# A recommendation tower: ten picked tables instead of six, per-sample products on strips, pairs regrouped by transfers

## The diff under test

The loop and the superblocks go; all 16 tiles of 128 samples are unrolled. Sixteen tables are gathered and ten are picked. A pick covers a block of two to four tiles (up to 512 samples), staggered by `STARTS`, and its result waits in `hotT`, a ring of four tiles, until `stage` copies it into `embT`. `embT` holds one tile, `featP` and `workP` have three banks each. Each sample has its own Gram matmul of 32 columns of weights by 26 columns, and four consecutive ones write to the four 32-partition strips. The pairs are put into the layout that the first layer wants by 36 transfers SBUF to SBUF for a chunk of two tiles (the last two tiles are chunks of their own). The bottom vectors come already transposed. The split of a table into a high and a low part goes by way of PSUM.

```diff
-HOT = [4, 2, 9, 21, 22, 24]
-GATHERED_TOO = [0, 1]
+STARTS = [[0, 4, 8, 12], [0, 2, 6, 10, 14], [0, 3, 7, 11, 14], [0, 2, 5, 9, 13]]
+HOT = [9, 2, 21, 4, 22, 7, 8, 24, 12, 13]
+KIND = [0, 0, 1, 1, 2, 2, 2, 3, 3, 3]
...
+GROUP = 4
+NGROUP = NCOLD // GROUP
+RING = 4
+LOADED = [1, 3, 5, 0, 2, 6, 8, 4, 7, 9]
+RAW_AT = ["E0", "E1", "E2", "W2", "H1", "GR", "W1", "W2", "H1", "GR"]
...
+CHUNKS = [[2 * c, 2 * c + 1] for c in range(7)] + [[14], [15]]
...
+        def window(t):
+            picks = [("pick", p, 0) for p in range(NPICK) if PICKS[p][1] == t + 1]
+            steps = []
+            tower = tower_steps(t)
+            if t % 2 == 0:
+                steps = picks + tower
+            else:
+                while picks or tower:
+                    steps += picks[:1] + tower[:1]
+                    picks, tower = picks[1:], tower[1:]
+            mixed = []
+            for g in range(NGROUP):
+                mixed += [("turn", t, g)] + steps[g:g + 1]
+            return mixed + steps[NGROUP:] + [("gram", t, 0), ("gram", t, 1)]
+
+        def prologue():
+            steps = []
+            for p in range(NHOT):
+                steps.append(("pick", p, 0))
+                if p % 2 == 1 and p // 2 < NGROUP:
+                    steps.append(("turn", 0, p // 2))
+            return steps + [("gram", 0, 0), ("gram", 0, 1)]
...
+            def regroup(c):
+                tiles = CHUNKS[c]
+                n = G * len(tiles)
+                for u in range(2):
+                    wait_work_copied(sp, ("gram", tiles[-1], u))
+                if c > 0:
+                    sp.wait_ge(work_full, WORK[("hidden1", c - 1, 1)] + 1)
+                for kt, rects in enumerate(PACK):
+                    for r in rects:
+                        j0, nj, ni = RECTS[r]
+                        at = PLACE[r][1]
+                        for q in range(Q):
+                            sp.dma_start(zT[at:at + ni * nj, kt, q * n:(q + 1) * n],
+                                         gram[32 * q:32 * q + ni, j0 - 1:j0 - 1 + nj, 0:n]).then_inc(z_in, 16)
...
-            with pool.Fori(0, NSB) as s:
-                for r in range(ROWS):
...
+            for t in range(NT):
+                for g in range(NGROUP):
+                    if t >= 2:
+                        pool.wait_ge(feat_full, FEAT[("turn", t - 2, g)] + 1)
+                    for f in range(GROUP * g, GROUP * (g + 1)):
                         nc.gpsimd.indirect_dma_start(
-                            rows[:, r, k + 1, :], None, tables[t],
-                            bass.IndirectOffsetOnAxis(ap=idx_cur[:, r, k:k + 1], axis=0),
-                        ).then_inc(rows_in[r][(k + 1) // 4], 16)
+                            rows[:, t % 2, f, :], None, tables[COLD[f]],
+                            bass.IndirectOffsetOnAxis(ap=idx_all[:, t, f:f + 1], axis=0),
+                        ).then_inc(rows_in[t % 2][g], 16)
...
+            def make_onehot(p):
+                n, _, tiles = PICKS[p]
+                cols = len(tiles) * P
+                dve.wait_ge(spread_done, p + 1)
+                for k, (lo, hi) in enumerate(PARTS[p]):
+                    j = CHUNK.index((p, k))
+                    if j >= 3:
+                        wait_onehot_used(dve, j - 3)
+                    nc.vector.tensor_tensor(
+                        onehot[:, j % 3, 0:hi - lo, 0:cols],
+                        idsP[0:HP, p % 2, 0:cols].unsqueeze(1).to_broadcast([HP, hi - lo, cols]),
+                        rowid[CUT[n]][:, lo:hi].unsqueeze(2).to_broadcast([HP, hi - lo, cols]),
+                        ALU.is_equal).then_inc(onehot_ready, 1)
...
+            def stage(t):
+                c = CHUNK_OF[t]
+                m = len(CHUNKS[c])
...
+                if t > 0:
+                    act.wait_ge(work_full, WORK[("gram", t - 1, 1)] + 1)
+                at = t % RING * P
+                for a in range(0, NHOT, 4):
+                    b = min(a + 4, NHOT)
+                    nc.scalar.copy(embT[:, :, 1 + NCOLD + a:1 + NCOLD + b],
+                                   hotT[:, a:b, at:at + P].rearrange("p f b -> p b f"))
...
+            def pick(p):
...
+                for k, (lo, hi) in enumerate(PARTS[p]):
+                    j = CHUNK.index((p, k))
+                    pe.wait_ge(onehot_ready, j + 1)
+                    for c in range(lo, hi):
+                        columns = onehot[:, j % 3, c - lo, 0:len(tiles) * P]
+                        nc.tensor.matmul(acc, hot_hi[n][:, c, :], columns, start=c == 0, stop=False)
+                        last = nc.tensor.matmul(acc, hot_lo[n][:, c, :], columns, start=False, stop=c == CUT[n] - 1)
...
-                for m in range(GU):
-                    at = (GU * u + m) * Q
-                    last = nc.tensor.matmul(gramP[0:GRAM_ROWS, b, m * Q * NJ:(m + 1) * Q * NJ],
-                                            embT[:, r % 2, at:at + Q, :].rearrange("p b f -> p (b f)")[:, 0:GRAM_ROWS],
-                                            embT[:, r % 2, at:at + Q, 1:NF], start=True, stop=True)
...
+                for m in range(G // 2):
                     for q in range(Q):
...
+                        b = G * q + (G // 2) * u + m
+                        last = nc.tensor.matmul(workP[32 * q:32 * q + 32, work_at(step), m * NJ:(m + 1) * NJ],
+                                                embT[:, b, :], embT[:, b, 1:NF], start=True, stop=True)
```

More of the change, by code:

```diff
@@ L45 @@
[L45 to L49, removed]
+H1, H2 = 512, 256
+NT = BATCH // P
+Q = 4
+G = P // Q
+FP = 32
+HP = 125
+STARTS = [[0, 4, 8, 12], [0, 2, 6, 10, 14], [0, 3, 7, 11, 14], [0, 2, 5, 9, 13]]
+HOT = [9, 2, 21, 4, 22, 7, 8, 24, 12, 13]
+KIND = [0, 0, 1, 1, 2, 2, 2, 3, 3, 3]
+NHOT = len(HOT)
+CUT = [TABLE_ROWS[t] // HP for t in HOT]
+COLD = [t for t in range(TABLES) if t not in HOT]
@@ new lines, with blocks @@
+NCOLD = len(COLD)
+ORDER = [0] + [t + 1 for t in COLD] + [t + 1 for t in HOT]
+GROUP = 4
[3 more added lines that the diff above has]
+RAW_AT = ["E0", "E1", "E2", "W2", "H1", "GR", "W1", "W2", "H1", "GR"]
+def blocks():
+    out = []
+    for n in range(NHOT):
+        starts = STARTS[KIND[n]]
+        for s, e in zip(starts, starts[1:] + [NT]):
+            tiles = sorted(range(s, e), key=lambda t: t % RING)
+            out.append((n, s, tiles))
+    return out
@@ new lines @@
+FIRST = [(n, s, tiles) for n, s, tiles in blocks() if s == 0]
+FIRST.sort(key=lambda b: LOADED.index(b[0]))
+LATER = sorted([b for b in blocks() if b[1] > 0], key=lambda b: b[1])
+PICKS = FIRST + LATER
+NPICK = len(PICKS)
+CHUNKS = [[2 * c, 2 * c + 1] for c in range(7)] + [[14], [15]]
+CHUNK_OF = {t: c for c, tiles in enumerate(CHUNKS) for t in tiles}
+CN = 2 * P
+RECTS = [(1 + 3 * m, min(3, NF - 1 - 3 * m), min(3 * m + 3, NF - 1)) for m in range((NJ + 2) // 3)]
+PACK = [[7, 5], [6, 4, 1], [8, 3, 2, 0]]
@@ L52, in w1_rows @@
+PLACE = {}
+KROWS = []
+for kt, rects in enumerate(PACK):
+    at = 0
+    for r in rects:
+        PLACE[r] = (kt, at)
+        at += RECTS[r][1] * RECTS[r][2]
+    KROWS.append(at)
 def w1_rows():
@@ L131, in dlrm_tower @@
         consts_ready = sem("consts_ready")
[L132 to L136, removed]
+        hi_ready = sem("hi_ready")
+        hi_shown = sem("hi_shown")
+        lo_ready = sem("lo_ready")
+        rows_in = [[sem(f"rows_in_{s}_{g}") for g in range(NGROUP)] for s in range(2)]
@@ L137, in dlrm_tower @@
+        spread_done = sem("spread_done")
         onehot_ready = sem("onehot_ready")
         onehot_used = sem("onehot_used")
[L139 to L164, removed]
-            return steps
@@ L167, in matrices, with tower_steps @@
-        def matrices(h):
-            groups = [("rows", 2 * h + 1, g) for g in range(len(FGROUPS[h]))]
+        feat_full = sem("feat_full")
+        feat_free = sem("feat_free")
+        emb_staged = sem("emb_staged")
+        work_full = sem("work_full")
+        work_act = sem("work_act")
+        work_dve = sem("work_dve")
+        z_in = sem("z_in")
+        y_stored = [sem(f"y_stored_{b}") for b in range(2)]
+        def tower_steps(t):
+            steps = []
+            for c, tiles in enumerate(CHUNKS):
+                if len(tiles) == 2 and t == tiles[-1] + 1:
+                    steps += [("hidden1", c, 0)]
+                if len(tiles) == 2 and t == tiles[-1] + 2:
+                    steps += [("hidden1", c, 1), ("hidden2", c, 0), ("y", c, 0)]
+                if len(tiles) == 1 and t == tiles[0] + 1:
+                    steps += [("hidden1", c, 0), ("hidden1", c, 1), ("hidden2", c, 0), ("y", c, 0)]
+            return steps
@@ L181, in dlrm_tower @@
[L181 to L203, removed]
@@ new lines, in prologue @@
+        def prologue():
[5 more added lines that the diff above has]
+            return steps + [("gram", 0, 0), ("gram", 0, 1)]
+        STEPS = prologue() + [x for t in range(1, NT) for x in window(t)] + tower_steps(NT)
```

(252 more changed lines are left out.)

396 lines of the change are left out of this document (131 added, 265 removed).

## What the kernel has to compute

```python
e = jnp.stack([tbl_0[ids[:, 0]], ..., tbl_25[ids[:, 25]]], axis=1)      # 2048 x 26 x 128
all_emb = jnp.concatenate([bottom_output[:, None, :], e], axis=1)      # 2048 x 27 x 128
gram = jnp.einsum('bfd,bgd->bfg', all_emb, all_emb)
z = gram[:, _TRIU_I, _TRIU_J]                                           # 2048 x 351
h = jnp.concatenate([z, r_bottom_output], axis=1)
h = jnp.maximum(h @ W_top1 + b_top1, 0.0)                               # 479 -> 512
h = jnp.maximum(h @ W_top2 + b_top2, 0.0)                               # 512 -> 256
y = h @ W_top3                                                          # 256 -> 1
```

## Baseline

| | before |
|---|---|
| time, median of 3 runs | 452.11 us |
| the profiled execution: span | 448.5 us |
| TensorE matmul busy | 381.0 us (85%) |
| TensorE weight load busy | 354.8 us (79%) |
| VectorE busy | 191.2 us (43%) |
| ScalarE busy | 187.8 us (42%) |
| GpSimd busy | 313.7 us (70%) |
| mean granted TensorE clock | 0.943 |
| DMA traffic | 27.93 MB, 17,189 packets |

### Its profile

One profiled execution on the slowest core, in us unless ns is written; L12 is line 12 of the kernel. 1 busy time (PEld: TensorE's weight loads), 2 busy tenths in 40 slices (PEclk: granted clock), 3 DMA queues, 4 the chain that ended last, 5 costly groups with the idle time before them and its releaser, 6 DMA issues.

```text
span 448.5 us, 7790 instructions
## 1 busy us (share of the span) xinstructions
PE 381.0 (85%) x2748; PEld 354.8 (79%) x2748; DVE 191.2 (43%) x357; ACT 187.8 (42%) x663; POOL 313.7 (70%) x336
## 2 busy tenths in 40 slices
PE   1434999995999979995999979995999979996787
PEld 0434899984999879984999879985999879986775
DVE  6552657233571527224472437315373336410221
ACT  1223484345452554335542454426442354426331
POOL 4877777777777777777777777777777777777200
PEclk9976999997999989998899989999799989999799
DMA  5442622222222222222222212212222222222000
GB/s 108 155 158 86 186 73 54 53 60 53 61 54 53 60 58 52 53 52 58 57 54 51 58 52 57 53 51 58 59 53 53 53 53 55 54 53 54 23 1 0
DMA packets 17189, 27.93 MB, mean 62 GB/s; under 512 B 8082, under 2 KB 10650, under 8 KB 17172
## 3 DMA queue, kind: packets, MB, share of 16 engines
q0 software_dynamic: 10496, 21.52, 18.9%
q1 hardware_dynamic: 6676, 6.18, 4.5%
HBM read 27.67 MB, written 0.01 MB: 62 GB/s over the span
## 4 chain that ended last, share of the span: by engine, by line
POOL 68%; issue 23%; PE 5%; DMA 1%; ACT 1%; POOLq 0%; DVE 0%; DVEq 0%
POOL rows L265 68%; PE gramP L531 2%; PE postP L576 1%; DMA idx_all<-ids 1%; PE postP L583 1%; DMA rows<-table,idx_cur 1%; PE postP L572 0%; PE featP L517 0%; PE postP L554 0%; ACT zrow L271 0%; POOLq L72 0%; PE postP L589 0%; PE postP L563 0%; ACT zT L271 0%; ACT idx_cur L411 0%
## 5 line engine op out<-in xcount | busy, mean ns | idle before, releaser
L265 POOL DMA_INDIRECT rows<-table,idx_cur x328 | 312.8, 954 | 103.6 <-issue 99.6
L531 PE MATMUL gramP<-embT 128*122 128x104 f32 x1024 | 129.9, 284 | 0.7
L363 DVE TENSOR_TENSOR onehot<-idsP,rowid 125x1024 fp32r<-125x1024 f32 (+1 forms) x88 | 110.0, 1292 | 47.0 <-PE featP L504 25.7
L531 PEld LDWEIGHTS gramP<-embT 128*122 128x122 f32 x1024 | 125.0, 200 | 4.1 <-ACT gram L271 2.8
L503 PE MATMUL featP<-onehot,hot_hi 125*128 125x256 f32 x376 | 100.7, 304 | 10.1 <-DVE hot_lo L339 7.9
L271 ACT COPY gram<-gramP 32x104 f32<-32x104 f32 x320 | 75.3, 235 | 48.7 <-PE gramP L531 45.7
L504 PE MATMUL featP<-onehot,hot_lo 125*128 125x256 f32 x376 | 95.6, 290 | 0.0
L517 PE MATMUL featP<-ident,rows 128*128 128x128 f32 x344 | 57.4, 289 | 44.0 <-DMA rows<-table,idx_cur 29.8
L271 DVE COPY gram<-gramP 32x104 f32<-32x104 f32 x192 | 51.4, 268 | 94.5 <-PE gramP L531 93.2
L503 PEld LDWEIGHTS featP<-onehot,hot_hi 125*128 125x128 f32 x376 | 74.9, 199 | 11.6 <-issue 9.9
L437 ACT COPY embT<-featP 128x512 f32<-128x512 f32 x96 | 53.0, 557 | 66.6 <-PE featP L517 65.9
(11 more groups left out here) (32 smaller groups left out, 141.3 us busy)
## 6 DMA issues: line engine op xcount, KB each, us to landing
rows<-table,idx_cur POOLq DMA_INDIRECT x328, 2.5
rows<-table SPq DMA_DIRECT2D x4, 500.0 KB
rows<-table SPq DMA_DIRECT2D x2, 625.0 KB
rows<-bottom SPq DMA_DIRECT2D x16, 64.0 KB, 1.8
w_sb<-w SPq DMA_DIRECT2D x1, 1024.0 KB
w_sb<-w SPq DMA_DIRECT2D x1, 512.0 KB
idx_all<-ids SPq DMA_DIRECT2D x1, 168.0 KB, 3.7
y<-yrow SPq DMA_DIRECT2D x8, 1.0 KB
```

Of the source, the lines that this page charges most:

```text
L265: nc.gpsimd.indirect_dma_start(rows[:, r, k + 1, :], None, tables[t], bass.IndirectOffsetOnAxis(ap=idx_cur[:, r, k:k + 1], axis=0),).then_ ...
L363: nc.vector.tensor_tensor(onehot[:, at % 2, k, 0:m, :], idsP[0:HP, b, at % 2, :].unsqueeze(1).to_broadcast([HP, m, HALF]), rowid[CUT[n]][: ...
L531: last = nc.tensor.matmul(gramP[0:GRAM_ROWS, b, m * Q * NJ:(m + 1) * Q * NJ], embT[:, r % 2, at:at + Q, :].rearrange("p b f -> p (b f)")[: ...
```

## Measured

Change in run time: +45.1%.

The kernel with the change takes 654.33 us (median of 4 runs, 652.98 to 658.18) against 451.31 us for the kernel before (4 runs, 450.39 to 452.41): a ratio of 1.451 with a 95% interval of 1.445 to 1.457. The profiled execution has a span of 651.2 us.

What follows compares the result with a forecast made beforehand. The prediction took TensorE, at about 370 us, to become the bound in place of GpSimd's gathers. Start 55 us, TensorE's remainder (370 - 28 - 5) and 20 us for the last regrouping gave 412 us, range 370 to 460.

Steps and rivals of the forecast that it cites:

- The regrouping is hidden except in the last chunk, where 20 us are allowed: Pair transfers before the first layer: 36 per chunk, hidden behind other work except in the last chunk, allowed 20 us.
- The gathers leave a floor near 362 us: GpSimd: 256 gathers at 1.257 us each are 322 us; about 10 us ahead and 30 us behind give the floor.
- TensorE's sum is about 370 us, and it becomes the bound: TensorE's work: picks at most 177 us, turns 28, tower about 100, spreads some 10, Gram products 55; about 370 us.
- The Gram products cost 0.013 us an instruction, 55 us, if the strips overlap: TensorE's 2,048 Gram matmuls, two instructions each: 0.028 us by columns, 117 us; estimated 0.013 us, 55 us, with overlapping strips.
- The first Gram comes near 55 us: Start: one-hots for ten tables 36 us, low halves 12 us, 8 us ahead; 28 us of picks done by then.
- The sum, term by term: Whole kernel: 55 us to the first Gram, TensorE's remaining 370 - 28 - 5 us, 20 us last regrouping; 412 us.
- The way to the other side that was named: Gram products: strips do not overlap, small instructions cost 0.035 us or more, 143 us; time about 500 us; slower had 0.18.

## Review

### Why the prediction failed

The forecast was 412 us, faster; the measured time is 654.33 us, against 451.31 us before. The main cause is the regrouping of the pairs of each chunk (two tiles of 128 samples; the last two tiles are chunks of their own) into the layout that the first dense layer reads: 36 SBUF-to-SBUF transfers per chunk, 324 in all, issued one after the other by the sync engine at a median of 0.768 us. With nine of the 36 (the other pairs left at zero) the kernel took 484.7 us: 169.6 us of the 203.0 us that the change cost hang on the 27 that were left out. With all 36 but a fraction of their data it took 617.1 us, so it is the number of transfers and not mainly what they carry. With half of them issued by ScalarE it took 544.7 us at an unchanged 0.78 to 0.79 us each, so it is the issuing engine's queue that is full.

- **"The regrouping is hidden except in the last chunk, where 20 us are allowed"** is the step that failed. It priced no issue. A chunk's row of 36 issues lasts 29.7 us; the work that TensorE has between the chunk's last Gram copy and its first layer is shorter (12.1 us in the fifth chunk, which left it standing for 18.7 us), and the last three chunks have next to none. Waits of 159.1 us for the pairs and 29.0 us for a load of bottom vectors queued behind the transfers make 188 us in place of 20. What the transfers replaced were transposes and their copies; the transposes had kept TensorE busy for 25.5 us before:

```profile
L554 PE MATMUL postP<-perm,gram 128*128 128x128 f32 x104 | 15.3, 274 | 0.8 <-issue 0.7
L563 PE MATMUL postP<-ident,zrow 128*128 128x128 f32 x64 | 10.2, 285 | 0.7 <-ACT zrow L271 0.7
```

No row on which the forecast rests shows what a transfer costs its issuer, but the trace of the kernel before has such rows (durations in ns: shortest, median, longest):

```profile
L239 SPq DMA_DIRECT2D rows<-bottom x12: 332/333/346, 54.0 to 319.7; - x12
...
L229 SPq DMA_DIRECT2D y<-yrow x8: 233/272/286, 97.9 to 446.9; - x8
```

At 0.333 us a row of 36 would be an estimated 12 us a chunk: enough to warn that the row must be counted, though under half of what it took. The 0.768 us of these transfers could not be read there.

- **"The gathers leave a floor near 362 us"**: there are 256 gathers, at 0.944 us busy where 0.954 us was taken. They never were the limit after; GpSimd waited 185.6 us for the transposes of earlier rows, which free its buffers.
- **"TensorE's sum is about 370 us, and it becomes the bound"**: it was busy for 383.4 us, so the size was near. That is in part luck: the Gram products came in under their term (45.8 us for 55 us) and the rest over theirs (338 us for 315 us); the forecast's spacings came from a stretch at a granted clock of 1.00, while the mean was 0.81 here. TensorE bounds the kernel with nine transfers (it has 76% of that kernel's chain), and there it shows that the plan had little to give: TensorE was busy for 378.8 us in that kernel and for 381.0 us before the change.
- **"The Gram products cost 0.013 us an instruction, 55 us, if the strips overlap"**: an instruction takes 0.010 to 0.012 us and the group is busy for 45.8 us. With all products of a strip (32 of the 128 output partitions) in a row, in place of the four strips in turn, it takes 0.029 us, near the 0.028 us scaled by columns. The page "TensorEngine Tiling (Array Packing)" of the Trainium skill says under Key Properties that tiles of the array can load weights and multiply in parallel; the two spacings agree with it. What was left out is 33.1 us of waits between them.
- **"The first Gram comes near 55 us"**: it came at 77 us. TensorE was busy for 44.7 us by then, where the sum had 33 us, and stood for 32 us, of which 12.4 us were waits for the low parts of the picked tables and 12.6 us waits that no releaser explains.
- The sum, term by term, from the windows before and behind the first Gram product (us, busy time and instructions of TensorE, its weight loads, VectorE, ScalarE and GpSimd, granted clock, DMA share, GB/s):

```profile
0.00:76.95 76.95, 44.70 (x212) 39.47 (x213) 54.99 (x42) 32.72 (x39) 46.31 (x56) 0.89 0.54 145
76.95:651.20 574.25, 338.72 (x5648) 290.58 (x5648) 191.64 (x149) 119.25 (x207) 196.26 (x208) 0.80 0.12 32
```

To the first Gram product 77 us in place of 55; behind it TensorE was busy for 338.7 us, where 337 were forecast (370 less the 33 done by then), and stood for 235.5 us in place of 20. Of these, 188.1 us hang on the transfers, 33.1 us lie in the Gram products, and the other 14.3 us are short waits in the dense layers and the end of the kernel.

- **The way to the other side that was named**, strips that do not overlap, was not what happened. The side "slower" had been given a chance of 0.18, at about 500 us and for that reason; the reason that did happen was not among those considered.

The page "DMA: Bandwidth & Descriptors" of the Trainium skill says, under "Issuing engines are not separate DMA queues", that issuing from several engines saves only the time on the issuing sequencer, usually small beside the transfer. The runs agree on what is saved and not on its size here: a transfer lands 1.8 us after the last issue, 36 issues take 29.7 us, and sharing them between two engines saved 110 us.

What is not settled: why the kernel with nine transfers (484.7 us) is still behind the 451 us of before. TensorE is as busy in it (378.8 and 381.0 us) but stands for 104.1 us in place of 67.5 us. Its trace puts 33.5 us into the waits of the Gram products, the first Gram product at 80.4 us in place of 53.4 us, and 23.5 us into what is left of the transfers; their shares of the time were not taken apart by runs. Nor was it tried to start a chunk's first layer later, which would leave the row of issues more work to hide behind.

### What to carry to other kernels

Count the transfers that one engine must issue between a producer and its consumer, and multiply by the time that one holds the queue (here 0.65 to 0.8 us for transfers from SBUF to SBUF, almost whatever their size, and 0.35 us for a 128 KB load in the same queue), before asking how many bytes they move. Compare that with the work that really stands between the two points, and look at the last chunks, where there is none. A load that stands behind such a row in the same queue comes late too, and stops an engine that had nothing to do with the row.

### What the runs showed of the hardware that was not expected

Four-strip Gram products with 26 columns ran at 0.010 to 0.012 us an instruction in turn and at 0.029 us strip by strip, a factor of about 2.5. At the fast spacing TensorE stood still for up to 2.5 us at a time, 33 us in all, mostly at places one, two or three times about 126 of its matmuls apart; at the slow spacing the same instructions left 1.4 us. Over the profile of the kernel after, the instruction queue moved 0.75 MB in 46 packets, 16 KB each; in the looped kernel before it moved 0.18 MB in 11, and its larger Gram products had 0.7 us of idle time. That the delivery of instructions is what TensorE waits for fits these numbers and is not shown.

A small transfer can hold its queue longer than a large one: the regrouping transfers, 1.1 to 18 KB, held it for 0.768 us (median), a load of bottom vectors, 64 or 128 KB, for 0.35 us.
